# Another order of the work within a step, and later steps at which the lead of the gathered sums shrinks, in a fused graph layer

## The diff under test

The lists of the orders are replaced for TensorE, ScalarE and VectorE. On TensorE "h_trans", "kv 0" and "kv 1" come to the front, "l1 0", "l1 1" and "combT" behind them; "agg soon 2" moves behind "l2 2", and the last two parts of "agg late" from the end of the step to before "l2 5" and before "l2 6". The other two engines' lists are rearranged to go with it. The lead of 4 now holds to step 7, that of 3 to step 15, that of 2 to step 22, and that of 1 from step 23. The same work is done in either kernel.

```diff
--- before.py
+++ after.py
@@ -347,28 +347,28 @@
 
 
 
-        PE_ORDER = ["x_trans", "l1 0", "l1 1", "combT", "agg soon 0", "q", "kv 0", "bias2", "l1 2", "agg soon 1",
-                    "agg soon 2", "l2 0", "h_trans", "kv 1", "l1 3", "l2 1", "kv 2", "norm", "gin1", "norm2",
-                    "agg late 0", "l1 4", "l2 2", "out 0", "out 1", "l2 3", "l1 5", "l2 4", "l1 6", "tok_trans",
-                    "l1 7", "l2 5", "router", "l2 6", "l2 7", "agg late 1", "agg late 2"]
-        ACT_ORDER = ["x_hi", "gelu 0", "comb_hi", "gelu_hi 0", "gelu 1", "q_neg", "gelu_hi 1", "loadxa soon",
-                     "store", "q_exp", "h_hi", "gelu 2", "gelu_hi 2", "kv 0", "spread", "loadxa late", "loadxs",
-                     "gelu 3", "relu", "relu_hi", "late_weights 9", "q_hi", "late_weights 10", "gelu_hi 3", "gelu 4",
-                     "gelu_hi 4", "gelu 5", "loadxn", "gelu_hi 5", "tok 0", "tok 1", "gelu 6", "tok_hi", "gelu_hi 6",
-                     "gelu 7", "gelu_hi 7", "top_exp"]
-        DVE_ORDER = ["hot soon 0", "x_lo", "comb_lo", "gelu_lo 0", "hot soon 1", "hot soon 2", "accbias",
-                     "hot late 0", "gelu_lo 1", "kv 0", "q_features", "h soon", "add 0", "h_lo", "kv 1",
-                     "hot late 1", "recip", "gelu_lo 2", "hot late 2", "kv 2", "q_norm", "add 1", "relu_lo",
-                     "late_weights 9", "q_lo", "late_weights 10", "x_bias", "gelu_lo 3", "add 2", "residual 0",
-                     "gelu_lo 4", "residual 1", "scales", "add 3", "gelu_lo 5", "add 4", "tok_lo", "gelu_lo 6",
-                     "acc", "add 5", "gelu_lo 7", "top", "add 6", "add 7", "weigh", "h late"]
+        PE_ORDER = ["x_trans", "h_trans", "kv 0", "kv 1", "l1 0", "l1 1", "combT", "q", "agg soon 0", "gin1",
+                    "bias2", "agg soon 1", "l1 2", "l2 0", "kv 2", "norm", "l1 3", "l2 1", "norm2", "l1 4", "l2 2",
+                    "agg soon 2", "out 0", "out 1", "l2 3", "l1 5", "l1 6", "l2 4", "agg late 0", "l1 7",
+                    "tok_trans", "agg late 1", "l2 5", "router", "agg late 2", "l2 6", "l2 7"]
+        ACT_ORDER = ["loadxa soon", "loadxs", "h_hi", "x_hi", "gelu 0", "comb_hi", "gelu_hi 0", "q_neg", "gelu 1",
+                     "q_exp", "gelu_hi 1", "gelu 2", "gelu_hi 2", "kv 0", "spread", "relu", "relu_hi",
+                     "late_weights 9", "store", "q_hi", "late_weights 10", "gelu 3", "gelu_hi 3", "gelu 4", "loadxn",
+                     "gelu_hi 4", "gelu 5", "gelu_hi 5", "tok 0", "loadxa late", "tok 1", "gelu 6", "gelu_hi 6",
+                     "tok_hi", "gelu 7", "gelu_hi 7", "top_exp"]
+        DVE_ORDER = ["x_lo", "hot soon 0", "x_bias", "kv 0", "h_lo", "kv 1", "comb_lo", "gelu_lo 0", "hot soon 1",
+                     "hot soon 2", "hot late 0", "accbias", "q_features", "gelu_lo 1", "recip", "add 0", "gelu_lo 2",
+                     "hot late 1", "kv 2", "q_norm", "relu_lo", "late_weights 9", "q_lo", "late_weights 10", "add 1",
+                     "gelu_lo 3", "residual 0", "residual 1", "h soon", "gelu_lo 4", "add 2", "scales", "gelu_lo 5",
+                     "acc", "add 3", "add 4", "gelu_lo 6", "tok_lo", "hot late 2", "add 5", "gelu_lo 7", "top",
+                     "h late", "add 6", "weigh", "add 7"]
         STAGE = {"a": ("loadxa", "hot", "agg", "h"), "p": ("loadxn",),
                  "m": ("combT", "comb_hi", "comb_lo", "bias2", "accbias", "l1", "gelu", "gelu_hi", "gelu_lo", "l2", "add", "store")}
         STAGE = {key: stage for stage, keys in STAGE.items() for key in keys}
         AHEAD = {"p": 1, "g": 0, "m": -1}
         BESIDE_TILES = 4
         LOOP_FROM = 2
-        PHASES = ((5, 4), (11, 3), (17, 2), (STEPS + 1, 1))
+        PHASES = ((8, 4), (16, 3), (23, 2), (STEPS + 1, 1))
 
         def lead_of(n):
 
```

## The computation

```python
xn = _layernorm(x)
agg = jax.ops.segment_sum(xn[src], dst, num_segments=6250)
h = (1.0 + eps[0]) * xn + agg
gnn = relu(h @ W1 + b1) @ W2 + b2
# linear attention, 8 heads of 32, over all nodes
q, k, v = elu(xn @ wq + bq) + 1, elu(xn @ wk + bk) + 1, xn @ wv + bv
kv, k_sum = einsum('blhd,blhe->bhde', k, v), sum(k, axis=1)
mix = (einsum('blhd,bhde->blhe', q, kv) / (einsum('blhd,bhd->blh', q, k_sum) + 1e-6)[..., None]) @ wo + bo
x = x + gnn + mix
tokens = _layernorm(x)
out = tokens
for e in range(8):                      # combine: the two best experts of a token
    out = out + combine[:, e:e+1] * (gelu(tokens @ w1[e] + b1[e]) @ w2[e] + b2[e])
return x + out
```

## Where the time went without the edit

| | us |
|---|---|
| median of 3 executions | 1253.05 (1252.65 to 1254.1) |
| profiled execution, its own time | 1252.65 |
| profiled execution, span of the trace | 1250.1 |
| TensorE matmul busy | 1135.7 (91%) |
| VectorE busy | 966.5 (77%) |
| GpSimd busy | 863.2 (69%) |
| ScalarE busy | 691.0 (55%) |
| idle of TensorE before the sums' matmuls | 27.8, of it 16.3 ended by a gather |
| idle of GpSimd before its gathers | 293.4, of it 289.8 with no wait that shows ("issue") |

### Profiler output for the unedited kernel

The page is one execution under the profiler, slowest core; times in us unless marked ns, Lnnn a source line. Parts: engine busy times, 40 slices in busy tenths (PEclk is TensorE's granted clock), DMA queues, the critical chain, the costliest instruction groups (busy, mean ns, idle before and its releaser), DMA issues.

```text
span 1250.1 us, 27095 instructions
## 1 busy us (share of the span) xinstructions
PE 1135.7 (91%) x8398; PEld 1006.9 (81%) x8398; DVE 966.5 (77%) x3372; ACT 691.0 (55%) x1445; POOL 863.2 (69%) x928
## 2 busy tenths in 40 slices
PE   0099996999899999999999999998999999999997
PEld 0077774789779998897899988887999889888897
DVE  7976567788678888887888888787888887878663
ACT  2865463555455556554565655544656555555463
POOL 3367777777777777777777777777777777777500
PEclk9999999899999999998999999999999999999998
DMA  9585644444444444444444444444444444444300
GB/s 288 178 268 174 211 133 147 123 133 124 131 133 123 137 141 132 124 129 131 123 137 126 139 132 132 124 139 123 131 131 141 132 124 132 138 129 124 100 13 12
DMA packets 110055, 170.15 MB, mean 136 GB/s; under 512 B 31481, under 2 KB 81399, under 8 KB 109942
## 3 DMA queue, kind: packets, MB, share of 16 engines
q0 software_dynamic: 42400, 115.71, 31.6%
q10 hardware_dynamic: 32240, 30.37, 7.7%
q1 hardware_dynamic: 35302, 22.70, 6.1%
HBM read 149.51 MB, written 19.20 MB: 135 GB/s over the span
## 4 chain that ended last, share of the span: by engine, by line
PE 55%; POOL 24%; issue 10%; DVE 6%; DMA 2%; ACT 1%; SPq 0%; POOLq 0%; ACTq 0%; DVEq 0%
POOL ring L692 24%; PE bank L1034 18%; PE bank L1021 16%; PE bank L955 9%; PE bank L988 4%; PE bank L1047 2%; PE bank L1153 2%; PE bank L998 1%; DVE onehot L1407 1%; DMA lx<-in_x 1%; DVE lstat L1327 1%; PE bank L1119 1%; DMA ring<-table_scratch,idx_stage 1%; PE bank L975 1%; DVE area L1512 0%
## 5 line engine op out<-in xcount | busy, mean ns | idle before, releaser
L692 POOL DMA_INDIRECT ring<-table_scratch,idx_stage x882 | 842.3, 955 | 293.4 <-issue 289.8
L1021 PE MATMUL bank<-tokT,we 128*128 128x256 f32 (+1 forms) x2400 | 322.5, 285 | 0.6 <-DVE wkv L1471 0.2
L1034 PE MATMUL bank<-we,wkv 128*128 128x256 f32 (+1 forms) x2352 | 320.8, 288 | 0.3 <-DVE wkv L1471 0.3
L1034 PEld LDWEIGHTS bank<-we,wkv 128*128 128x128 f32 (+1 forms) x2352 | 299.2, 193 | 4.3 <-issue 1.1
L1021 PEld LDWEIGHTS bank<-tokT,we 128*128 128x128 f32 x2400 | 298.0, 190 | 5.0 <-issue 1.5
L835 ACT ACTIVATE bank<-bank,be 128x256 f32<-128x256 f32 (+1 forms) x400 | 160.2, 440 | 153.9 <-PE bank L1021 143.7
L955 PE MATMUL bank<-ring,onehot 128*128 128x512 f16 x882 | 215.7, 391 | 27.8 <-DMA ring<-table_scratch,idx_stage 16.3
L1512 DVE SCALAR_TENSOR_TENSOR area<-bank,comb,area 128x256 f32<-128x256 f32 (+1 forms) x392 | 171.3, 477 | 47.2 <-PE bank L1034 45.7
L955 PEld LDWEIGHTS bank<-ring,onehot 128*128 128x128 f16 x882 | 83.1, 99 | 119.2 <-issue 17.1
L1407 DVE TENSOR_SCALAR onehot<-iota_h,dst_rel 128x128 f16<-128x128 f16 x882 | 160.4, 279 | 4.1
L842 ACT ACTIVATE wkv<-bank 128x512 fp32r<-128x512 f32 (+1 forms) x200 | 117.8, 589 | 34.1 <-PE bank L1034 32.5
(11 more groups left out here) (156 smaller groups left out, 1487.8 us busy)
## 6 DMA issues: line engine op xcount, KB each, us to landing
ring<-table_scratch,idx_stage POOLq DMA_INDIRECT x882
area<-xn_scratch ACTq DMA_DIRECT2D x48, 256.0 KB
table_scratch<-ring SPq DMA_DIRECT2D x12, 512.0 KB, 3.7
xn_scratch<-lx SPq DMA_DIRECT2D x6, 1024.0 KB, 6.7
area<-in_x ACTq DMA_DIRECT2D x24, 256.0 KB
out<-area ACTq DMA_DIRECT2D x24, 256.0 KB
lx<-in_x SPq DMA_DIRECT2D x5, 1024.0 KB, 13.3
stage_w<-in_we ACTq DMA_DIRECT2D x16, 256.0 KB, 3.5
```

The source lines that it names most:

```text
L692: pool.indirect_dma_start(out=ring[:, u, j, :].bitcast(F32), out_offset=None, in_=table_d.bitcast(F32), in_offset=bass.IndirectOffsetOnAxi ...
L1021: last = pe.matmul(tokens(halves(bank_), s)[:, half], weight[:, wp, k, half * P:(half + 1) * P], tokens(act_parts[:, ap], s)[:, k], start= ...
L1034: last = pe.matmul(halves(bank_)[0:r, t, :], act_parts[:, ap, k, t * P:t * P + r], weight[:, wp, k, :], start=n == 0, stop=n == len(pairs) ...
```

## A guess before measuring

GpSimd's row gathers were taken to set the pace. Behind tile 47's last third, 42.6 us instead of 33.2 adds 9.4 us: 1253.05 + 9.4 = 1262.5 us, range 1256 to 1269 us.

## On the chip

The edit cost 0.68% of the run time.

| | before | after |
|---|---|---|
| median, us | 1253.96 (5 runs, 1252.65 to 1256.7) | 1262.78 (5 runs, 1256.55 to 1268.75) |
| profiled execution, its own time | 1252.65 | 1263.66 |
| its span | 1250.1 | 1261.8 |

The ratio is 1.0068, with a 95% interval of 1.0041 to 1.0097: the change costs 0.7%, or 8.8 us between the medians. Executions of one kernel scatter by about as much: the five of the kernel after by 12 us, the five of before by 4 us, but 13 further executions of before, measured beside the experiments, by 9.5 us (1249.9 to 1259.42). So one profiled execution tells where the time goes better than it tells how much it is.

A forecast was written before the change was run, and what follows sets the result against it.

The forecast's parts named there:

- What paces the kernel: Whole kernel: GpSimd's gathers take 45.3 us per two tiles, TensorE's step 40.6 us, so TensorE gains about 4.7 us, then waits.
- Main cause of the slower time: Steps 22 and 23: tile 47 summed late in step 22, leaving 42.6 us behind its last third instead of 33.2.
- The sum: Behind tile 47's last third: 2.3 us matmuls, 3.1 us products, 37.2 us step 23; 9.4 us more than before.
- Which piece TensorE waits for: End of step 22: the last third of tile 47, still landing near 1158.7 us, ahead of "l2 6" and "l2 7".
- What the new orders do: Each step: "agg late 2" ahead of the step's end, "agg soon 2" later; 3.1 us of products behind tile 47, already counted.
- GpSimd held up in step 0, by 0 to 3 us: Step 0: sums come later in the new order, which may hold GpSimd up by 0 to 3 us.
- The strongest way to the other side: Step 23 to end: tile 47 not limiting, TensorE finishes behind the last gather near 1182; time 1247 us; faster: chance 0.07.

## Looking back

### Why the prediction was right, and where a step of it was off

**What paces the kernel: right, and shown.** The prediction said that GpSimd's row gathers, 22.7 us for a tile, set the pace, and that TensorE (40.6 us for a step of two tiles, against 45.3 us of gathers) always catches up with them and waits. With three of a tile's 18 gathers left out and TensorE's work kept, the kernel before took 1224.19 us instead of 1253.6, and the one after 1229.64 us instead of 1262.8. In the full kernel after the change TensorE waits 18 times for a gather, 23.4 us in all.

**Main cause of the slower time: right, and shown.** It is the switch from a lead of two tiles to a lead of one, moved from step 17 to step 23. With it TensorE must sum tile 47 in step 22, where the old schedule sums it in step 23. The gathers can't be hurried, so nearly all of step 23 now stands behind the landing of that tile: step 24 began 41.1 us after the last third of tile 47, where it was 33.2 us. With that one switch moved, and nothing else, the kernel took 1269.03 us (ratio 1.0104, 1.006 to 1.0148); with all three switches moved 1269.22 us (1.0116, 1.0088 to 1.0144). The change as a whole took 1262.78 us (1.0068, 1.0041 to 1.0097), and with the new orders and only the last switch 1261.0 us (1.0062, 1.0037 to 1.0086). So moving the first two switches as well makes no difference that the runs can see, in either set of orders.

**The sum: right in its parts, to 1.5 us, and closer in the total than it deserved.** The prediction put 2.3 us of matmuls, 3.1 us of products and 37.2 us of step 23 behind the last third of tile 47, 42.6 us where the kernel before had 33.2, and so 9.4 us more. Measured were 41.1 us, 7.9 us more: step 23 took 36.9 us, and the six matmuls took 1.5 us and not 2.3. The 2.3 us were read from the kernel before, where they followed a wait of 4.29 us at a mean granted clock of 0.60 (from 1158.7 to 1163.0 us); after the change they followed 0.20 us of idle time, and the mean granted clock from 1158 to 1237 us was 1.00, the 2.4 GHz level. With the new orders and only the last switch moved, the same matmuls took 2.7 us at the 1.2 GHz level, and the stretch was 42.4 us, nearly the 42.6 of the forecast. The medians are 8.8 us apart, 0.6 us from the forecast of 9.4; single executions of one kernel lie up to 12 us apart, so a match that close is luck. The span of the profiled execution grew by 11.7 us, of which 4.6 us are a gather stream that was slower in that execution (949 ns in the median; 946 ns with the same orders in another run).

**Which piece TensorE waits for: right in the new order, by a margin that the prediction had not worked out.** The prediction named only the last third of tile 47, at the end of step 22. In the trace after the change that wait is 0.20 us long. A longer one stands ahead of it, 2.36 us for the middle third of tile 46, over at 1133.26 us, and from there TensorE had 29.8 us of other work up to the last third of tile 47. The 24 gathers between the two landings took 30.0 us. With the new orders and only the last switch moved, TensorE came to the last third of tile 47 earlier and waited 1.50 us for it. So tile 47 does set the end, but only just, and that the prediction could leave tile 46 out is in part luck. With the old orders the same reading failed: for the phases alone I had expected 6.3 us by the last third of tile 47, and it was 15 us, because the old order wants the last third of tile 46 early in step 22 (its matmuls began at 1135.54 us, with 68.6 us of work ahead of step 24).

**What the new orders do: partly missed.** The prediction counted them as moving the last third of the step's second tile ("agg late 2") ahead of two experts' products, a cost of 3 us. Their larger effect is the other way. They ask for the parts of the first tile of a step later ("agg soon 2" 23 us into step 22), so that the ratio with all three switches moved is 1.0068 and not 1.0116. By these ratios that is about 6 us given back, with intervals that just touch (1.0041 to 1.0097 and 1.0088 to 1.0144). The timelines give 3.5 to 4.8 us of it: with the old orders 68.6 us of work stand behind tile 46, less 22.7 us for the gathers of one tile, so 45.9 us behind the last third of tile 47, against 41.1 and 42.4 us with the new ones. The new orders with the old last switch were not measured, since they can't run as they are: "h_trans", which needs the sums of both tiles of its step, stands ahead of "agg soon", which with a lead of one sums the second of them, so TensorE would wait for work of its own that comes later. From step 23 on, with the late switch, that tile is summed already or doesn't exist. The late switch is thus the price of these orders.

**GpSimd held up in step 0, by 0 to 3 us: did not happen.** Its waits for TensorE come to 1.5 us in the whole kernel after, and to 3.4 us before. What such a pause would cost, another run suggests: with the first two switches moved to steps 8 and 15 and the last left at 17, GpSimd waited 4.0 us once for a free part of the ring, and the kernel took 1258.62 us (ratio 1.0037, 1.0013 to 1.006), where I had expected no change. The pause is the cause as far as one trace shows it; that longer waits of TensorE in the early steps would do it is contradicted by the pairs of runs above.

**The strongest way to the other side: did not come.** It had TensorE finish right behind the last gather. After the change the last gather starts at 1183.1 us, and its tile is summed in its place in step 23, from 1193 to 1201 us, without a wait: TensorE was behind the gathers by then, with steps 23 to 25 still to run from 1167.4 us on.

What stays open is the size of a few microseconds: the executions of the kernel after lie between 1256.55 and 1268.75 us, and the rows show two things that vary between executions (the gather stream, worth 3 to 5 us; and the granted clock, worth 4.8 us in the last step and 2.4 us behind one wait of another kernel), not what makes them vary. Over the whole kernel, the fastest of those executions had a mean granted clock of 0.985 and the slowest 0.968.

### What to carry to other kernels

Where an engine that can't be hurried feeds one that is nearly as busy, find the consumer's last waits for it and add up what the consumer still has to do behind each; the end is the largest of these sums, so all pieces of the last steps must be tried, not just the last one. Asking for the data earlier in the first steps cost nothing here, while the same shift in the last steps was paid in full. Keep the feeder from pausing: the 4.0 us that it once lost were not made up.

### What the runs showed of the hardware

**A loop's second and later turns stall TensorE for 2 to 4 us.** With the gathers lightened, most steps take 40.6 us before and 40.7 us after, but some take 42.9 to 44.8. They are the steps that open the second or a later turn of a loop (the program writes the middle steps of each lead as a loop of two steps a turn): 9, 15 and 21 before, and 4, 6, 12, 14 and 20 after. The kernel before loses most of the time as a wait for a one-hot of VectorE, the kernel after a good half of it as a gap on TensorE itself, each shown here at the first such place in the lightened kernels:

```profile
554.77 1.47 PE L955 MATMUL bank<-ring,onehot 128*128 128x512 f16 x6 [3.38 <-DVE onehot L1407]
```

```profile
359.84 1.88 PE L1021 MATMUL bank<-xT,wq 128*128 128x256 f32 x12 [1.98 <-issue]
```

In sum it is 11.6 us over three places before and 14.6 us over five after, above 40.6 and 40.7 us a step. In the full kernels a wait for a gather follows each such place, so that most of it is hidden. The Trainium skill, on its page "Runtime: NRT & Kernel Launch", section "Instruction fetch mechanics", says that a taken branch whose target is out of the window that has been fetched makes the engine wait for a fetch. The trace agrees in the place of the stalls, which follow the jumps back, and not in the first turn; that a fetch is what ends them, no row here shows.

**Behind a wait TensorE sometimes runs at half its clock, and the length of the wait alone doesn't tell when.** Six matmuls of 128x512 behind a wait for a gather took 2.7 us at the 1.2 GHz level (mean granted clocks of 0.50 and 0.51) after 1.50, 2.36 and 3.39 us of idle time, and 1.5 us at the 2.4 GHz level (1.00) after 2.36 and 3.16 us, all between 1130 and 1164 us of four kernels that do the same work. After the 3.39 us it was 18 matmuls, 5.1 us long where they took 2.7 us at the higher level.

**A gather keeps GpSimd for 0.95 us.** The gathers follow each other at 1.26 us in the mean, with 946 ns of busy time in the median and 0.30 us before the next. Those two numbers are the same where 15 gathers are made for a tile instead of 18; the mean busy share of the 16 DMA engines is 0.4 to 0.5 meanwhile, so they are not full. The Trainium skill, "DMA: Bandwidth & Descriptors", section "SWDGE vs HWDGE vs iDMA", says that for a DMA issued from GpSimd its own cores compute the descriptors in software. The 946 ns of busy GpSimd agree with that; no run here shows what fills them.
